# An attention and spectral-convolution kernel: u stored by image and half, padded frequency rows in DRAM, and row groups of 128/56 and 96/96

## The diff under test

u is laid out in DRAM by image, half of the token row, image row and token, so that one load per image fills 128 partitions. Each frequency's block in `y_bins` and `yinv` gets 4 KB of padding behind its 256 KB. The forward stage splits the 184 columns into 128 and 56 (before 96 and 88). The inverse stage takes 96 and 96: its second group begins 8 columns earlier (`LAST` is 88), with zero rows in the inverse table for the 8 columns that both groups read.

```diff
-                    dst = u_dram[i:i + 1].rearrange("a (y r q x) n -> (a r) q y x n", y=ROWS, r=NPAIR, q=2)
-                    sp.dma_start(dst[r, q], uhl[64 * q:64 * q + 64, r].rearrange("p a b -> p (a b)"))\
+                    b, row, t = i // STRIPS, ROWS * (i % STRIPS), PQ * (2 * (r % 2) + q)
+                    sp.dma_start(u_dram[b, r // 2, row:row + ROWS, t:t + PQ, :], uhl[64 * q:64 * q + 64, r].rearrange("p a b -> p (a b)"))\
...
 GROUPS = ((0, RANGES[0][0]), (RANGES[0][0], 2 * NFA))
+FGROUPS = ((0, P), (P, 2 * NFA))
+LAST = 2 * NFA - RANGES[0][0]
+YROW, YPAD = 2 * 2 * NBIN * B * P, 1024
...
-        row = col - RANGES[0][0] * g
+        row = col - LAST * g
...
+def bins(y, fa, fz):
+
+    return y[fa:fz, 0:YROW].rearrange("f (q r n c) -> f q r n c", q=2, r=2, c=B * P)
...
             for b in range(B):
-                ub = u_dram[STRIPS * b:STRIPS * b + STRIPS].rearrange("s (a h t) c -> h (s a) (t c)", h=2, t=H)
-                for h in range(2):
-                    sp.dma_start(u[64 * h:64 * h + 64, b].rearrange("p t c -> p (t c)"), ub[h]).then_inc(u_in, 16)
+                sp.dma_start(u[:, b].rearrange("p t c -> p (t c)"), u_dram[b].rearrange("h a t c -> (h a) (t c)")).then_inc(u_in, 16)
             for w in range(H // SUB):
-                for g, (a, z_) in enumerate(GROUPS):
+                for g, (a, z_) in enumerate(FGROUPS):
                     sp.wait_ge(y_dve if g else y_act, 2 * SUB * (w + 1))
                     for h in range(2):
                         n = 16 * h + SUB // 2 * w
                         for q in range(2):
-                            sp.dma_start(y[a // 2:z_ // 2, q, :, n:n + SUB // 2, :].rearrange("f r n c -> f r (n c)"),
+                            sp.dma_start(bins(y, a // 2, z_ // 2)[:, q, :, n:n + SUB // 2, :].rearrange("f r n c -> f r (n c)"),
...
-                sp.dma_start(Y[:], y[2 * unit:2 * unit + 2].rearrange("f q r n c -> (q r n) f c"))\
+                sp.dma_start(Y[:], bins(y, 2 * unit, 2 * unit + 2).rearrange("f q r n c -> (q r n) f c"))\
...
-        rows = [z_ - a for a, z_ in GROUPS]
+        groups = ((0, RANGES[0][0]), (LAST, 2 * NFA))
+        rows = [z_ - a for a, z_ in groups]
...
-                             yinv[a // 2:z_ // 2, q, :, SUB * c:SUB * c + SUB, :].rearrange("f r n c -> f r (n c)"))\
+                             bins(yinv, a // 2, z_ // 2)[:, q, :, SUB * c:SUB * c + SUB, :].rearrange("f r n c -> f r (n c)"))\
...
-    u_dram = dram("u_dram", [NSTRIP, STOK, 2 * P], F16)
+    u_dram = dram("u_dram", [B, 2, HH, TAU // 2, 2 * P], F16)
...
-    y = dram("y_bins", [NFA, 2, 2, NBIN, B * P])
-    yinv = dram("yinv", [NFA, 2, 2, NBIN, B * P])
+    y = dram("y_bins", [NFA, YROW + YPAD])
+    yinv = dram("yinv", [NFA, YROW + YPAD])
```

More of the change, by code:

```diff
@@ L1428, in _ @@
         def _(pe):
-            pe.wait_ge(u_in, 16 * B * 2)
+            pe.wait_ge(u_in, 16 * B)
             for t in range(H):
-                for g, (a, z_) in enumerate(GROUPS):
+                for g, (a, z_) in enumerate(FGROUPS):
                     if t >= 2:
@@ L1442, in _ @@
         def _(act):
-            m = GROUPS[0][1] - GROUPS[0][0]
+            m = FGROUPS[0][1] - FGROUPS[0][0]
             for t in range(H):
@@ L1453, in _ @@
         def _(v):
-            m = GROUPS[1][1] - GROUPS[1][0]
+            m = FGROUPS[1][1] - FGROUPS[1][0]
             for t in range(H):
@@ L1577, in _ @@
                     sp.wait_ge(by_act[0], count(0, ("out", unit - 1)))
-                    sp.dma_start(yinv[2 * unit - 2:2 * unit].rearrange("f q r n c -> (q r n) f c"), Yi[:])\
+                    sp.dma_start(bins(yinv, 2 * unit - 2, 2 * unit).rearrange("f q r n c -> (q r n) f c"), Yi[:])\
                         .then_inc(yi_stored, 16)
@@ L1819, in _ @@
                     sp.wait_ge(done, n - NBUF + 1)
-                a, z_ = GROUPS[g]
+                a, z_ = groups[g]
                 sp.dma_start(yt[n % NBUF][0:z_ - a].rearrange("p n c -> p (n c)"),
-                             yinv[a // 2:z_ // 2, q, :, SUB * c:SUB * c + SUB, :].rearrange("f r n c -> f r (n c)"))\
+                             bins(yinv, a // 2, z_ // 2)[:, q, :, SUB * c:SUB * c + SUB, :].rearrange("f r n c -> f r (n c)"))\
                     .then_inc(y_in[n % NBUF], 16)
```

## The computation

```python
x = x + local_attention_7x7(group_norm(x))           # layer 0
t = tokens(x)                                         # [4, 4096, 128]
t = t + attn_and_ffn(layer_norm(t))                   # layer 1
u = layer_norm(t)                                     # [4, 4096, 128]
# spectral part, for each of 4 prefixes of the sequence (1, 1/2, 1/4, 1/8):
Vf = rfft(phi, n=8192)                                # 16 filters
U_plus = irfft(Vf * rfft(u, n=8192))[:, :sl]          # and U_minus with alternating signs
out = einsum('btkd,k,kde->bte', U_plus, sigma ** 0.25, M_plus)   # + U_minus, M_minus
out = out + sum_i shift(u, i) @ M_u[i]                # 3 lags
t = t + sum(stacked outputs * straight-through one-hot weights)
```

## The kernel as it stood

| | |
|---|---|
| median of 3 runs | 4410.47 us |
| the profiled execution | 4408.4 us, span 4406.6 us |
| granted TensorE clock, mean | 0.883 |
| stretch 0 to 2254 us (preparation and strips) | PE busy 1974.27 us, DMA share 0.08 |
| 2254 to 2550 us (end of strips, spectral preparation) | PE busy 93.48 us, DMA share 0.35 |
| 2550 to 2600 us (u is loaded) | PE busy 1.26 us, DMA share 0.91 |
| 2600 to 2705 us (forward) | PE busy 54.41 us, DMA share 0.72 |
| 2760 to 4240 us (channel mix) | PE busy 1357.47 us, DMA share 0.35 |
| 4240 to 4407 us (inverse) | PE busy 94.99 us, DMA share 0.89 |

### Profiler output for the unedited kernel

The page is one execution under the profiler, slowest core; times in us unless marked ns, Lnnn a source line. Parts: engine busy times, 40 slices in busy tenths (PEclk is TensorE's granted clock), DMA queues, the critical chain, the costliest instruction groups (busy, mean ns, idle before and its releaser), DMA issues. The chain is left out here.

```text
span 4406.6 us, 147307 instructions
## 1 busy us (share of the span) xinstructions
PE 3596.1 (82%) x60425; PEld 2677.6 (61%) x60425; DVE 2759.3 (63%) x9374; ACT 2495.0 (57%) x4718; POOL 447.6 (10%) x646
## 2 busy tenths in 40 slices
PE   3899989989989989989854133999999799979856
PEld 2667767767767767767643112777777577756632
DVE  4447667666666766666754523777777577767621
ACT  3456666675676676665521112777777577756621
POOL 2001001001001001001001100111111111111100
PEclk7679999999999999999965566999999899989965
DMA  5000000000000000000013477223333423344459
GB/s 197 15 8 25 13 24 24 17 19 24 17 19 24 22 14 24 24 12 24 11 64 58 98 177 184 63 68 81 68 76 77 89 72 74 75 89 81 85 158 268
DMA packets 258759, 282.17 MB, mean 64 GB/s; under 512 B 129917, under 2 KB 196109, under 8 KB 252229
## 3 DMA queue, kind: packets, MB, share of 16 engines
q1 hardware_dynamic: 258193, 275.01, 24.8%
q0 software_dynamic: 32, 0.00, 0.0%
HBM read 155.85 MB, written 119.11 MB: 62 GB/s over the span
## 5 line engine op out<-in xcount | busy, mean ns | idle before, releaser
L1753 DVE COPY cm_W<-cm_ring 128x512 f32<-128x512 f32 x1472 | 956.4, 693 | 289.7 <-PE cm_ring L1622 276.2
L1712 ACT COPY cm_W<-cm_ring 128x512 f32<-128x512 f32 x1472 | 933.6, 700 | 324.7 <-PE cm_ring L1622 323.3
L1642 PE MATMUL cm_Zp<-cm_W,cm_X 128*16 128x128 f32 x23552 | 816.7, 276 | 32.1 <-issue 31.4
L1642 PEld LDWEIGHTS cm_Zp<-cm_W,cm_X 128*16 128x16 f32 x23552 | 583.0, 97 | 131.9 <-issue 49.6
L603 PE MATMUL st_psF<-k_w2T,st_h 128*128 128x128 f32 x4096 | 612.0, 298 | 4.3 <-DVE st_y L857 4.3
L603 PEld LDWEIGHTS st_psF<-k_w2T,st_h 128*128 128x128 f32 x4096 | 528.4, 203 | 78.3 <-issue 65.6
L1622 PE MATMUL cm_ring<-cm_V,cm_M 54*128 54x128 f16 x11776 | 511.8, 220 | 59.9 <-DMA cm_M<-mrows 42.8
L1622 PEld LDWEIGHTS cm_ring<-cm_V,cm_M 54*128 54x128 f16 x11776 | 347.6, 95 | 252.8 <-issue 204.4
L789 DVE CUSTOM_DVE_ANT_0 st_Sm<-st_psS,k_mask 128x196 f32<-128x196 f32 x1024 | 308.5, 357 | 283.0 <-issue 89.6
L688 ACT COPY st_PT<-st_psT 98x512 f32<-98x512 f32 x512 | 298.5, 583 | 317.8 <-PE st_psT L538 316.7
L538 PE MATMUL st_psT<-k_ident,st_Pr 128*98 128x128 f32 x2048 | 360.8, 304 | 79.9 <-ACT st_PT L688 63.6
(11 more groups left out here) (299 smaller groups left out, 4300.3 us busy)
## 6 DMA issues: line engine op xcount, KB each, us to landing
cm_Y<-y_bins SPq DMA_DIRECT2D x46, 512.0 KB, 3.9
zd<-cm_Zs SPq DMA_DIRECT2D x184, 128.0 KB, 4.0
cm_Zt<-zd SPq DMA_DIRECT2D x46, 512.0 KB, 3.5
yinv<-cm_Yi SPq DMA_DIRECT2D x46, 512.0 KB, 3.0
st_strip<-xn_pad SPq DMA_DIRECT2D x32, 490.0 KB, 3.6
cm_M<-mrows SPq DMA_DIRECT2D x48, 288.0 KB
y_bins<-fw_y SPq DMA_DIRECT2D x32, 384.0 KB
iv_y<-yinv SPq DMA_DIRECT2D x16, 768.0 KB
```

The costliest lines, as they stand in the source:

```text
L1642: mm = pe.matmul(Zp[32 * j:32 * j + 16, s // 4, P * (s % 4):P * (s % 4) + P], X[unit % 2][:, n, r, 1 - w:3 - w].rearrange("d v s b -> d (v ...
L1712: act.copy(w_part(r, 2 * k + n, 1), ring[n][:, 1, :].rearrange("d (s c) -> d c s", c=2 * BINS))\
L1753: v.tensor_copy(w_part(r, 2 * k + n, 0), ring[n][:, 0, :].rearrange("d (s c) -> d c s", c=2 * BINS))\
```

## Forecast, written ahead of the run

Transfers were taken to bound the two short stages around the channel mix. About 9 us from the load of u, 13 from the stores of y and 10 from the inverse sum to 32 us off: 4378 us, range 4360 to 4397.

## Timing with the edit

Faster: a run takes 1.3% less time than it did.

The changed kernel took 4350.72 us (median of 4 runs, 4344.82 to 4355.16) beside 4414.41 us for the kernel before. The ratio is 0.9865, with a 95% interval of 0.984 to 0.9891: 48 to 71 us less. The forecast was 4378 us, with 4360 to 4397 as its range; the direction was right and the gain was twice the one forecast.

What follows compares the result with a forecast made beforehand.

Steps and rivals of the forecast that it cites:

- the load of u: Before the forward stage: filling 128 partitions from contiguous 2 MB at 250 to 260 GB/s saves about 9 us of 41.8.
- the stores' term: Forward stage's stores of y: the busiest DMA engine carries 12 rows per pair of stores instead of 14; about 13 us less.
- The inverse: Inverse stage: half of its 32 jobs go from 88 to 96 rows, 0.6 us a job, 10 us less.
- What the forecast left at zero: Image strips and channel mix keep their instructions, nothing expected; padding may spread DRAM accesses better, also given nothing.
- strongest way to the other side: Stores: 56 rows as 8 on 7 engines, 14 us more; load and padded layout slower too: 4415 us; chance of slower 0.04.

## Review

### Why the gain was twice the one forecast

**Main cause.** The kernel got faster because three stretches that waited for transfers got shorter, and in each of them because of how a transfer is cut, not because of where the data lie in DRAM. The wait for u fell from 41.8 to 23.0 us, the rest of the forward stage from 109.5 to 91.7, the inverse from 167.1 to 152.0: 51.7 of the 63.7 us between the two traces. The other 12 us lie in stages that the change leaves alone. The forecast had the three stretches and their sign, and gave them 9, 13 and 10 us. The step that failed is the size of the terms, the load of u above all; the stores' term came near its size by a rule that the runs bear out only in part.

**The load of u (forecast 9 us, measured 18.8): the largest miss.** The forecast took 250 to 260 GB/s from the inverse stage as the best rate that a load can have. The changed kernel loads at 365 GB/s. The inverse's rate was no ceiling for these transfers, and packet size is not why: with u loaded in packets of 8 KB, the size of the inverse's, the rate was 371 GB/s. What holds the inverse's loads to about 250 GB/s was not tested. What the kernel before suffered from was loads that fill 64 partitions: with the new layout and loads of 64 partitions the wait was 42.4 us, as with the old layout, and with eight loads of 1 MB that fill 128 partitions it was 22.6 us. So neither the layout nor the size nor the number of these transfers matters, only the partitions that one transfer fills. The engines were no less busy in the slow case (a share of 0.95, and 0.88 in the changed kernel), but a packet of 16 KB took 1285 ns against 611. The slow packets could be read before the change: 201 GB/s at a share of 0.95 is 13 GB/s per busy engine, while the stores of y had 242 GB/s at 0.77, 20 GB/s per busy engine.

The Trainium skill has this as a rule, in "SBUF — State Buffer", section "Door 1: The DMA port swizzle": partitions 0 to 63 reach 8 of the 16 ports through which DMA enters SBUF, and the odd ports serve 64 to 127. It gives 218 GB/s as the limit for 64 partitions and 436 for 128. The 198 to 201 GB/s measured here with 64 partitions agree; 365 and 371 GB/s over the whole wait with 128 lie below its limit. In its section "Can I just issue two DMAs to hit both halves?" it says that two transfers in flight to the two halves do not add up, and none of the three kernels here with loads of both halves in flight waited less than 41.8 us.

**The stores of y (forecast 13 us, measured 17.8).** The step held that rows are dealt in equal whole numbers over DMA engines and that the engine with most rows sets the time, 14 before and 12 after. With the groups put back to 96 and 88 in both stages the rest of the forward stage took 106.0 us instead of 91.7, so 14.3 of the 17.8 us are the groups'; without padding it took 91.0, so padding gives nothing; the last 3.5 us differ between two traces with the same groups and are not explained. The size was thus nearly right, and in part by luck. The dealing is real, but it counts frequencies: the number of packets open at once stood at 16 and 11 with groups of 96 and 88, at 16 and 14 with 128 and 56, at 14 and 12 with 112 and 72, and at 13 and 10 with 104 and 80. Those are the largest divisors, up to 16, of the number of frequencies in each transfer, not of rows: 48, 44, 64, 28, 56, 36, 52, 40. For the change itself both counts give 14 and 12 rows. That the busiest engine sets the time fails: with 104 and 80 it carries 16 rows, which would be 106 us, and the stores took 90.4, the shortest but for 128 and 56. Four stores of 128 rows, 8 on each engine, took 5.5 us, and four of 96 rows, 6 on each engine, 6.2. What the step left out is again the partitions. Stores of 56 rows, all from the first 64 partitions, moved 200 GB/s with packets of 299 ns, and stores of 128 rows 383 GB/s with packets of 159. The rows from the first 64 partitions are 120 per pair in the changed kernel and 128 in the three other splits. By an estimate from the 200 GB/s this accounts for 5 of the 11 to 17 us between them; how the rest splits between idle engines and other causes was not tested.

The Trainium skill states the dealing in "DMA: Bandwidth & Descriptors", section "Why a DMA increments its semaphore by 16 and not by 1": the engine count is the largest up to 16 that divides the slowest dimension of both access patterns. The traces agree with it in all eight counts above.

**The inverse (forecast 10 us, measured 15.1).** The second group's jobs went from 88 to 96 rows, 44 frequencies on 11 engines to 48 on 16, and although 8 rows are loaded only to be multiplied by zeros, the share of busy DMA engines rose from 0.70 to 1.02. The forecast worked out 3.5 and 3.2 us a job, took 0.6 us for each of the 16 jobs because the engines would be evenly loaded and the loads of t would gain too, and came to 10 us. The number of packets open at once did go from 11 to 16. The fourteen such jobs behind the first loads of t came every 3.80 us before and every 3.14 after, 9.2 us in all: this difference was priced right. What the term did not price by itself is the rest: 1.4 us until the first job, 0.4 until the fourteen, 1.5 around the second loads of t, 1.6 in the second half of the jobs, which have 96 rows in both kernels, and 1.0 behind the last job. Between single traces differences of this size are not clear of scatter. In the seven traces with 96 rows the fourteen jobs came every 3.10 to 3.26 us; with 96 and 88 rows put back they came every 4.31 us, and 4.42 without padding. The inverse then took 173.7 and 179.4 us, against 167.1 in the kernel before, so the groups' share is 15 to 27 us. What makes executions with 88 rows differ so much was not found.

**What the forecast left at zero.** It expected nothing from strips and channel mix. Their times do differ between the two traces, by 18.4 us less and 4.8 more, but not by the change: over ten traces the strips ended between 2274.1 and 2301.4 us and the channel mix took 1529.4 to 1544.7, without regard to layout, padding or groups. The earliest end came with the old layout of u. The strips' end goes with TensorE's granted clock, which stood at its lower level for 388 us up to it before and for 313 us after; for the channel mix no such reason was found. The forecast's strongest way to the other side, 56 rows as 8 on 7 engines, is refuted by the 14 packets open at once.

**Why the range missed.** 51.7 us off 4410.5 is 4359, at the very edge of the range of 4360 to 4397; the median of four runs lay 8 us lower still, within the scatter of stages that the change leaves alone. So the number fell out of the range by the mis-sized terms and by chance together. The range treated the terms as if they could err up or down; the load was priced by a rate already reached elsewhere in the kernel, and here that price erred to one side.

### What to carry to other kernels

Divide the rate of a transfer stretch by the share of busy DMA engines before pricing it. A low rate per busy engine meant here that packets were slow (64 partitions or fewer per transfer), and a low share that engines were left out (44 frequencies on 11 of 16). The first was mended by the partitions that one transfer fills, the second by an outermost count with a large divisor up to 16, even at the price of loading some rows for nothing. A mean over two kinds of transfer hides both: price each kind by itself, as the 128-row and the 56-row stores show. Price the mended transfer by its own kind, not by a mixed stretch of another stage; and where stages of several hundred us scatter by 15 to 27 us, judge an edit by the stage it touches.

### What was not expected of the hardware

- Stores of 128 rows moved 383 GB/s and those of 56 rows, all from the first 64 partitions, 200 GB/s, with 4 KB packets of 159 and 299 ns (medians): the halving seen in the loads of u shows in stores too.
- With transfers of 88 rows 11 packets were open at once in each of the three traces that have them, but the rate in a stretch ranged over 161, 168 and 206 GB/s between the traces of three kernels.
- 4 KB of padding behind each block of 256 KB changed neither the stores (91.0 us without, 91.7 with) nor the loads of the inverse (153.3 and 152.0).
